# Weight quantization jobs in batches of 16 on the first eight tiles, instead of eight on all sixteen

## What was changed

The number of weight jobs emitted after a tile becomes 16 for tiles 0 to 7 and 0 for tiles 8 to 15. The jobs and their order among themselves stay as they are.

```diff
@@ -800,7 +800,7 @@
                   [t, :, :, :],
                   N1S[:, 1024:2048].rearrange("p (c n) -> p c n", c=8),
                   ["n1st"], ["d_n1scr"], k=4)
-            for _ in range(8):
+            for _ in range(16 if t < 8 else 0):
                 _emit_tern()
         while tern_jobs:
             _emit_tern()
```

## The program it belongs to

```python
def weight_quant(w):
    scale = 1.0 / jnp.clip(jnp.mean(jnp.abs(w)), 1e-05)
    q = jnp.clip(jnp.round(w * scale), -1.0, 1.0) / scale
    return w + jax.lax.stop_gradient(q - w)

def bitlinear(x, w, b):
    xq = act_quant(rmsnorm(x))
    wq = weight_quant(w)
    return jnp.einsum('bsd,fd->bsf', xq, wq) + b
...
x = _layernorm(x + attention(x, Wq, Wk, Wv, Wg, Wo))   # last step: o @ Wo
h = gelu(bitlinear(x, w1, b1))
x = _layernorm(x + bitlinear(h, w2, b2))
```

## The kernel as it stood

| | before |
|---|---|
| time, median of 2 runs | 3349.57 us (3348.88 to 3350.26) |
| profiled execution's own time | 3349.53 us |
| its span on the slowest core | 3348.0 us |
| spans of the 8 cores | 3318.7 to 3348.0 us |
| PE busy | 1284.7 us (38%) |
| DVE (VectorE) busy | 1490.6 us (45%) |
| ACT (ScalarE) busy | 778.7 us (23%) |
| attention-output stage with the weight jobs | from about 1437 to 1985 us of the span |
| in 1437 to 1702 us: DVE, PE busy | 158.03 us, 46.80 us of 265 us |
| in 1702 to 1986 us: DVE, PE busy | 168.18 us, 48.95 us of 284 us |

### Profiler output for the unedited kernel

How to read it: one execution, slowest core, us unless ns; L and a number is a source line. 1 busy time by engine, 2 the same in 40 slices (tenths; PEclk the granted TensorE clock), 3 DMA queues, 4 the chain that set the end, 5 groups by cost and what they waited for, 6 DMA issues and landing times.

```text
span 3348.0 us, 24446 instructions; the slowest of 8 cores (3318.7 to 3348.0 us)
## 1 busy us (share of the span) xinstructions
PE 1284.7 (38%) x5750; PEld 591.1 (18%) x5750; DVE 1490.6 (45%) x3096; ACT 778.7 (23%) x1696; POOL 194.8 (6%) x264
## 2 busy tenths in 40 slices
PE   4655454454454443211211223343333333343332
PEld 1222121221222221100000001111111111111111
DVE  0144333334434433255565555444444445444444
ACT  1100233333443442111110112222222222222221
POOL 0000101101101100011111100000000000000000
PEclk9866666565555555555555556666666666666665
DMA  5211202202202202333333320000000000000000
GB/s 83 38 35 35 66 8 74 49 30 74 74 5 74 74 5 93 69 92 106 90 101 100 91 75 8 13 13 13 13 13 13 13 13 13 13 12 14 10 7 13
DMA packets 136222, 145.10 MB, mean 43 GB/s; under 512 B 89616, under 2 KB 106128, under 8 KB 134928
## 3 DMA queue, kind: packets, MB, share of 16 engines
q0 software_dynamic: 35904, 61.62, 8.1%
q1 hardware_dynamic: 60880, 65.13, 6.3%
q10 hardware_dynamic: 39296, 16.79, 2.0%
HBM read 129.61 MB, written 29.36 MB: 47 GB/s over the span
## 4 chain that ended last, share of the span: by engine, by line
DVE 33%; PE 30%; issue 12%; ACT 12%; DMA 11%; DVEq 1%; ACTq 1%; POOL 0%; POOLq 0%; SPq 0%
PE ps L823 7%; PE ps L920 7%; PE ps L388 3%; PE ps L275 2%; DMA lneg<-w1t 2%; DMA lneg<-w2t 2%; DVE u1b L894 2%; DVE wsl L898 2%; DVE remz L886 2%; PE ps L392 2%; ACT remz L849 2%; DVE wsl L890 2%; DVE wmp L359 2%; DMA od<-ostg 2%; PE ps L259 2%
## 5 line engine op out<-in xcount | busy, mean ns | idle before, releaser
L904 PE MATMUL pt<-c_iden,wsl 128*128 128x128 bf16 x512 | 62.2, 308 | 810.6 <-DVE wsl L898 801.4
L571 DVE SCALAR_TENSOR_TENSOR ssb<-ps,ssb 128x128 f32<-128x128 f32 x288 | 83.9, 291 | 437.2 <-ACT ostg L552 393.6
L823 PE MATMUL ps<-bigb,wsl 128*128 128x512 bf16 x1024 | 245.3, 404 | 22.5 <-DMA wsl<-n1scr 22.5
L539 PE MATMUL ps<-amsk,biga 64*128 64x64 bf16 x256 | 52.7, 206 | 479.2 <-ACT sbf L534 318.7
L920 PE MATMUL ps<-biga,wsl 128*128 128x512 bf16 x1024 | 226.3, 382 | 1.3 <-ACT wsl L909 1.3
L830 DVE SCALAR_TENSOR_TENSOR lneg<-ps,scp,cuml 128x512 f32<-128x512 f32 x128 | 96.1, 751 | 252.7 <-ACT lneg L836 128.5
L700 PE MATMUL ps<-wsl 128*128 128x512 bf16 x256 | 90.7, 532 | 294.6 <-DVE remz L713 270.0
L904 PEld LDWEIGHTS pt<-c_iden,wsl 128*128 128x128 bf16 x512 | 50.8, 140 | 825.6 <-issue 825.6
L909 ACT ACTIVATE wsl<-pt 128x1024 bf16<-128x1024 bf16 x64 | 65.6, 1024 | 487.3 <-PE pt L904 480.0
L508 ACT ACTIVATE khts<-pt,sct 64x128 bf16<-64x128 bf16 x288 | 103.8, 360 | 148.9 <-PE ps L515 59.1
L823 PEld LDWEIGHTS ps<-bigb,wsl 128*128 128x128 bf16 x1024 | 105.7, 104 | 156.0 <-issue 51.3
(11 more groups left out here) (161 smaller groups left out, 2730.7 us busy)
## 6 DMA issues: line engine op xcount, KB each, us to landing
lneg<-w1t POOLq DMA_DIRECT2D x64, 256.0 KB, 3.0
lneg<-w2t POOLq DMA_DIRECT2D x64, 256.0 KB, 3.1
qscr<-biga SPq DMA_DIRECT2D x32, 256.0 KB, 2.3
lneg<-w1t SPq DMA_DIRECT2D x4, 2048.0 KB, 8.8
cuml<-w1t SPq DMA_DIRECT2D x4, 2048.0 KB, 9.2
lneg<-w2t SPq DMA_DIRECT2D x4, 2048.0 KB, 8.1
cuml<-w2t SPq DMA_DIRECT2D x4, 2048.0 KB, 9.1
u1b<-xtm SPq DMA_DIRECT2D x16, 512.0 KB, 3.5
```

What stands on the lines that cost most here:

```text
L539: lambda q, psO=psO, row0=row0, v_c=s["v_c"]: q.matmul(psO[:, 0:64], v_c, amsk[row0:row0 + 64, 0:64], start=True, stop=False),
L571: q.scalar_tensor_tensor(ssb[:, nxt * 128:nxt * 128 + 128], psO[:, 64:192], 1.0, ssb[:, cur * 128:cur * 128 + 128], ALU.bypass, ALU.add),
L823: mms = [(lambda q, c=c, s=s, bank=bank, n1a=n1a: q.matmul(ps[bank][:, 0:512], n1a[:, c * 128:(c + 1) * 128], t1q[:, c * 4096 + s * 512:c ...
L904: trs = [(lambda q, cb=bb * 8 + kk, kk=kk, pv=pv: q.transpose(pv[:, kk * 128:(kk + 1) * 128], N2TM[:, cb * 128:(cb + 1) * 128], c_iden[:]) ...
```

## Timing with the edit

The kernel now needs 0.81% more time.

| | before | after |
|---|---|---|
| time, median | 3350.3 us (10 runs, 3341.89 to 3370.31) | 3377.0 us (11 runs, 3373.1 to 3391.85) |
| profiled execution's own time | 3349.53 us | 3374.87 us |
| its span on the slowest core | 3348.0 us (core 1) | 3373.3 us (core 7) |
| mean of the spans of the 8 cores | 3335.9 us | 3365.6 us |

The ratio is 1.0081, with a 95% interval of 1.0062 to 1.0099: about 27 us slower, where 20 were forecast.

What follows compares the result with a forecast made beforehand. The prediction took VectorE to set the pace in the attention-output stage. Lost hidden loads, bared input loads and the bared last store summed to 9 + 6 + 6 = 21 us on 3349.6, giving 3370 us, range 3355 to 3390.

Steps and rivals of the forecast that it cites:

- VectorE's chain sets the pace of the stage, and TensorE bounds nothing: Attention-output stage: 16 tiles, each a serial chain on VectorE and ScalarE, then weight jobs; TensorE mostly idle; no work removed.
- Each batch merged into another loses its two hidden loads: Weight-job batches: eight added jobs cost 19.6 us against 18.4 us for a batch of eight; 1.2 us, eight times, 9 us.
- That pace comes from two buffers' round trip: Weight jobs: two staging buffers hide only a batch's first two loads; VectorE then waits for each, 2.45 us a job.
- In the second half the load of x is bared: Between second-half tiles: the next tile's input load lands some 0.9 us after VectorE is free, seven times, 6 us.
- At the stage's end the last store is bared: End of the attention-output stage: the last tile's store is no longer covered by weight jobs, 6 us.
- Eight cores' loads collide in the first half: Rival, first-half batches: 112 awaited loads each 0.5 us longer, 56 us more, 3427 us; chance 0.04 for over 2% slower.

## Looking back

### Why the prediction was nearly right

The main cause of the measured 27 us is that the change took away work behind which loads, stores and ScalarE's work had been hidden, and added none. The attention-output stage grew by 27.8 us (mean of eight cores), while the durations of VectorE's instructions in it add up to 345.3 us against 345.2. The largest single part, 12.6 us (10.7 of it idle time right before a weight job), is loads of weight blocks that had landed behind a tile's chain (its serial instructions from the residual sum to the last subtraction) and are now waited for. With four staging buffers under both batchings that part shrank to 2.2 us.

- **VectorE's chain sets the pace of the stage, and TensorE bounds nothing.** Right but for the gaps between tiles of the second half, where ScalarE takes part (below). With four staging buffers the stage took 464.7 us instead of 583.5, with TensorE's work unchanged.

- **Each batch merged into another loses its two hidden loads: forecast 1.2 us, eight times, 9 us.** The mechanism was right, the size too small: 12.6 us, 1.6 us for each. The forecast took 19.6 us for eight added jobs (2.45 us each) and 18.4 us for the batch of eight they replace, both from one batch on core 1, which had the shortest stage of all (578.6 us against a mean of 583.5); eight times 1.2 us is 9.6 us and was put down as 9. On the mean of all cores the ninth to the sixteenth job of a merged batch start 2.52 us apart, 20.2 us for eight, and a batch of eight of the kernel before, other than the first, takes 18.8 us. That is 1.4 us. The rest, about 0.2 us, is that the first eight jobs of a merged batch take that much longer than a batch of eight. So the pace was the term too small, and the batch it was set against was too small as well, which hid part of the error. The waits are spread out in the same way: ahead of the third to the eighth job in the kernel before they are 2.64, 0.81, 1.72, 0.74, 1.53 and 0.78 us, ahead of the ninth to the sixteenth in the changed kernel 1.05 to 1.28 us.

- **That pace comes from two buffers' round trip.** Right. A buffer's next load is issued some 0.6 us after its job ends and lands 3.0 to 3.1 us later; with the 1.26 us of a job that is close to 5 us for two buffers, 2.5 us a job. With four buffers and batches of eight the waits over all 128 jobs fell from 136.0 to 22.4 us and the kernel took 3227.78 us against 3344.85, 3.6% less (ratio 0.9636). The Trainium skill, page "DMA: Bandwidth & Descriptors", section "Anatomy of one DMA — SWDGE (gpsimd) path", gives a fixed part of about 2.0 us and bytes over 436 GB/s for one such transfer, an estimate of 2.6 us for 256 KB. By that fit most of the time does not depend on the size. The traces here have medians of 3.0 to 3.1 us with two buffers and 3.4 to 4.8 us with four, above that figure, and agree in that: twice as many in flight brought nearly the full gain.

- **In the second half the load of x is bared: forecast 0.9 us, seven times, 6 us.** The wait was there: 7.7 us in all. Calling it the load's price was wrong, and the sum incomplete. ScalarE's work of the previous tile, the eviction of the transposes and the issue of their store, ends only about 1.4 us after the next tile's residual sum could have been done. It delayed the square, ScalarE's first instruction of the chain, by 0.25 us more in each gap, which is 1.7 of the 2.0 us more in the chains; the other 0.3 us, in the third tile, is not explained. With x loaded a tile ahead into its own buffer the wait for x was gone, and the chains with the gaps still took 280.4 us instead of 281.0: ScalarE's wait stands behind the load's. So the gaps cost 7.7 + 1.7 = 9.4 us, not 6.

- **At the stage's end the last store is bared: forecast 6 us.** Right: the tail, from VectorE's last instruction in the stage to its first in the next, grew from 7.2 to 12.7 us, 5.5 us. With the batches of 16 after every second tile, so that the last tile kept one, the tail was 6.9 us.

- **Eight cores' loads collide in the first half, up to 56 us.** Not so. The loads that VectorE waits for, from the third of a batch on, landed after 3.13 us on the mean of all cores, against 3.26 us before. Spreading the merged batches over the whole stage left the kernel still 22 us slower than before, with 8.6 us of it in the batches instead of 12.6, and these loads landed after 3.06 us. Whether concentration added any of the 4 us between the two is open: two kernels with equally concentrated batches had 317.6 and 315.0 us in them.

The parts, 12.6 us for the merged batches, 9.4 for the gaps, 5.5 for the tail and 0.3 unexplained, make 27.8 us against 9 + 6 + 6 = 21 us forecast.

### What to carry to other kernels

In this kernel independent work between the links of a serial chain was worth most when it was spread evenly: every chain hides one pool of loads (as many as there are staging buffers), and every batch hides the hand-over of one tile to the next. Merging batches lost both, without a single instruction more. Before moving such work about, compare its pace in a batch with the engine's own: 2.5 us a job against 1.26 us was the sign that two buffers were too few, and two more were worth over 100 us, where the placing of the jobs was worth 27 us with two buffers and 17 us (in the stage) with four. And behind a bared wait look for the next one, on another engine, before giving the first its full price.

### What the hardware showed that was not expected

Doubling the loads in flight lengthened each from 3.0 us to between 3.4 and 4.8 us, and still the waits of 128 jobs fell from 136.0 to 22.4 us. With two buffers the waits alternate: in the kernel before, the fourth, sixth and eighth job of a batch wait 0.7 to 0.8 us and the fifth and seventh 1.5 to 1.7 us, which fits two buffers that are freed only 1.26 us apart by the first two jobs and whose loads stay unevenly spaced; in batches of 16 this evens out to 1.05 to 1.28 us. Issuing a store from ScalarE's queue holds back ScalarE's next instruction: with x in a buffer of its own, its input was ready at 1919.66, and from the end of the eviction (1920.53) to the start of the square (1921.07) 0.54 us passed, of which the issue took 0.37 us.
